# Two adjacency layers on eight cores: low parts and transposes change engine and place around the short steps

## What was changed

In a short step, ScalarE and VectorE now take q and k first and then h, VectorE makes both low parts of h (GpSimd made the second), and the transposes of P leave the step. In the step behind it (the third of the four), VectorE makes y's low parts, then both transposes of the short step's P, then `omain`; the next pair's low parts of q and k come before that step's own transposes; GpSimd makes the first low part of the attended P; and `statistics1` comes ahead of the row sums. On TensorE all of the q and k product and chunk 0 of the second phase of `wo` come before attention, and the rest of `wo` is put between and behind its two phases.

```diff
--- before.py
+++ after.py
@@ -446,11 +446,6 @@
                 pool.tensor_tensor(in_quarters(pT[1][:, e, :, :]), turned_home(g)[:, :, e, :, :].rearrange("p a c j -> p c a j"),
                                    in_quarters(f32(pT[0][:, e, :, :])), ALU.subtract).then_inc(pT_ready, 1)
 
-            def hT_lo(n, part):
-                pool.wait_ge(hi_done["ht"], count_of(n, part))
-                pool.tensor_tensor(in_quarters(hT[1][:, chunks_of(part), :]), h_chunks(part),
-                                   in_quarters(f32(hT[0][:, chunks_of(part), :])), ALU.subtract).then_inc(drained["ht"], 1)
-
             def oT_lo(g):
                 pool.wait_ge(oT_hi_done, g + 1)
                 c = g % PAIRS
@@ -482,6 +477,8 @@
                 i, c = divmod(g, PAIRS)
                 for k in output_split_in(g):
                     oT_lo(k)
+                if short(g - 1):
+                    pT_lo_of_turned(g - 2, 0)
                 if 2 <= g < 2 + DC:
                     weight_lo("wo", g - 2)
                 if g in W1_LO_STEPS:
@@ -508,8 +505,6 @@
                     scales(mv1, mv1_ready, ve1, var1_ready, rs1, rs1_ready, 1, range(NT))
                     shifts(mv1, rs1, rs1_ready, nm1, nm1_ready, 1, range(NT))
                     pool.dma_start(obias[:, :], bo.partition_broadcast(P)).then_inc(bo_loaded, 16)
-                if short(g):
-                    hT_lo(i + 1, 1)
                 if c == (3 if by_dma(g) else 1) and i >= 1 and g != FIRST_BY_DMA:
                     add_bo(i)
                 if g == 2:
@@ -635,6 +630,8 @@
                     orest_of(g - 2)
                 if g >= 1 and finished_in(g - 1):
                     hi_of_both(*finished_in(g - 1))
+                if short(g - 1):
+                    orest_of(g - 3)
                 for k in output_split_in(g):
                     if k >= PAIRS and k % PAIRS == 0:
 
@@ -668,14 +665,13 @@
                     for t in range(NT):
                         normalised(i - 2, t)
                 if short(g):
+                    hi_of_both("qk", g + 2)
                     hi_of_both("ht", i + 1)
-                    hi_of_both("qk", g + 2)
-                    orest_of(g - 2)
-                else:
+                elif not short(g - 1):
                     for k in attended_in(g):
                         orest_of(k)
-                    if c == 1 and i + 1 < NB:
-                        hi_of_both("ht", i + 1)
+                if c == 1 and i + 1 < NB and not short(g):
+                    hi_of_both("ht", i + 1)
                 if g == 2:
                     hi_of_both("adj", 0)
                 if g == LAST - 1:
@@ -685,6 +681,8 @@
                         pT_hi_of_turned(LAST_BY_DMA, e)
                 if g + 2 <= LAST and not short(g):
                     hi_of_both("qk", g + 2)
+                if short(g - 1):
+                    orest_of(g - 2)
                 if g == LAST_BY_DMA + 1:
                     oT_hi(LAST_BY_DMA - 1)
                 if g == 2 * PAIRS:
@@ -879,6 +877,8 @@
                 if 1 <= g < LAST and finished_in(g - 1):
                     drain_both(*finished_in(g - 1))
                 if short(g - 1):
+                    blocks_of(g - 1, 0)
+                    blocks_of(g - 1, 1)
                     omain_of(g - 3)
                 dve.wait_ge(score_filled, (g + 1) * 2)
                 logits(g, 0)
@@ -890,14 +890,16 @@
                     drain_both("wo", NB - 2)
                 if g == 0:
                     weight_lo("wv", 1)
-                if g - 2 in attended_in(g):
+                if g - 2 in attended_in(g) and not short(g - 1):
                     pT_lo_of_turned(g - 2, 0)
+                if short(g - 1) and i + 2 < NB:
+                    statistics1(i + 2)
                 row_sums(g, 0)
                 if g - 2 in attended_in(g):
                     pT_lo_of_turned(g - 2, 1)
                 if g == 0:
                     drain_both("qk", 1)
-                if c == 2 and i + 2 < NB:
+                if c == 2 and i + 2 < NB and not short(g - 1):
                     statistics1(i + 2)
                 if c == 3 and i >= 1:
                     statistics2(i - 1)
@@ -911,14 +913,15 @@
                     mean_variance(st1, stats1, mv1, mv1_ready, i + 2, range(NT))
                 if c == 3 and i >= 1:
                     mean_variance(st2, stats2, mv2, mv2_ready, i - 1, range(NT))
-                if by_dma(g):
-                    blocks_of(g, 0)
-                    if short(g):
-                        drain("ht", i + 1, 0)
-                    blocks_of(g, 1)
                 if short(g):
                     drain_both("qk", g + 2)
-                else:
+                    drain_both("ht", i + 1)
+                elif by_dma(g):
+                    if short(g - 1):
+                        drain_both("qk", g + 2)
+                    blocks_of(g, 0)
+                    blocks_of(g, 1)
+                if not short(g) and not short(g - 1):
                     for k in attended_in(g):
                         omain_of(k)
                 if c == 1 and i + 1 < NB and not short(g):
@@ -930,8 +933,10 @@
                 if g == LAST_BY_DMA + 1:
                     for e in range(2):
                         pT_lo_of_turned(LAST_BY_DMA, e)
-                if 1 <= g and g + 2 <= LAST and not short(g):
+                if 1 <= g and g + 2 <= LAST and not short(g) and not short(g - 1):
                     drain_both("qk", g + 2)
+                if short(g - 1):
+                    omain_of(g - 2)
                 if c == 3 and FIRST_BY_BLOCKS <= i + 2 < NB:
                     n = i + 2
                     if n > FIRST_BY_BLOCKS:
@@ -1255,11 +1260,12 @@
                     rows_phase("wo", i - 1, 0, ALL_K[:3])
                     qk_phase(g + 2, 1, ALL_K[:2])
                     rows_phase("wo", i - 1, 0, ALL_K[3:])
+                    qk_phase(g + 2, 1, ALL_K[2:])
+                    rows_phase("wo", i - 1, 1, ALL_K[:1])
                     attend_phase(g - 2, 0)
-                    qk_phase(g + 2, 1, ALL_K[2:3])
+                    rows_phase("wo", i - 1, 1, ALL_K[1:2], swapped=False)
                     attend_phase(g - 2, 1)
-                    qk_phase(g + 2, 1, ALL_K[3:])
-                    product_phase(g, 1)
+                    rows_phase("wo", i - 1, 1, ALL_K[2:], swapped=False)
                     continue
                 product_phase(g, 0)
                 if short(g):
```

## What the kernel has to compute

```python
# x: (64, 256, 512), adj: (256, 256) of zeros and ones, 8 heads of 64
h = relu(layernorm(x))
q, k, v = h @ Wq + bq, h @ Wk + bk, h @ Wv + bv
scores = q @ k.T / 8 + (1 - adj) * -1e9          # for each head
x = x + (softmax(scores) @ v) @ Wo + bo
h = relu(layernorm(x))
x = x + (adj @ h) @ W1 + b1
```

## The kernel as it stood

| | before |
|---|---|
| median of 3 runs, us | 338.15 |
| lowest run, us | 337.36 |
| profiled execution, its own time, us | 339.79 |
| its span on the slowest core, us | 338.0 |
| TensorE matmul busy, us | 326.7 (97%) |
| VectorE busy, us | 260.6 (77%) |
| ScalarE busy, us | 226.0 (67%) |
| GpSimd busy, us | 195.7 (58%) |
| chain that ended last: TensorE, VectorE, ScalarE | 73%, 10%, 8% |

### Its profile

One profiled execution on the slowest core, in us unless ns is written; L12 is line 12 of the kernel. 1 busy time (PEld: TensorE's weight loads), 2 busy tenths in 40 slices (PEclk: granted clock), 3 DMA queues, 4 the chain that ended last, 5 costly groups with the idle time before them and its releaser, 6 DMA issues.

```text
span 338.0 us, 10622 instructions; the slowest of 8 cores (335.5 to 338.0 us)
## 1 busy us (share of the span) xinstructions
PE 326.7 (97%) x4239; PEld 307.4 (91%) x4239; DVE 260.6 (77%) x722; ACT 226.0 (67%) x591; POOL 195.7 (58%) x225
## 2 busy tenths in 40 slices
PE   8999799999999999999999999999999999999996
PEld 8989799899989999899998999989998999899885
DVE  4697757697779976999588987899777974668663
ACT  2778668677887667667775678766786567765340
POOL 2174845766578736486556864488384565674340
PEclk9999999999999999999999999999999999999999
DMA  6959600000001175535944366544743351000103
GB/s 161 279 186 214 161 4 2 2 3 4 2 0 33 35 193 157 191 119 153 258 148 143 116 133 241 188 128 127 206 168 110 111 161 59 2 2 3 64 1 124
DMA packets 26073, 37.13 MB, mean 110 GB/s; under 512 B 2332, under 2 KB 17704, under 8 KB 26024
## 3 DMA queue, kind: packets, MB, share of 16 engines
q1 hardware_dynamic: 25864, 35.93, 35.8%
q0 software_dynamic: 160, 0.52, 1.6%
HBM read 21.24 MB, written 15.20 MB: 108 GB/s over the span
## 4 chain that ended last, share of the span: by engine, by line
PE 73%; DVE 10%; ACT 8%; issue 3%; DMA 2%; SPq 2%; POOL 1%; ACTq 0%; POOLq 0%; DVEq 0%
PE dense L1076 31%; PE dense L1020 21%; PE probT L1183 8%; PE score L1162 6%; DMA xr<-L_gnn_Wv 2%; ACT prob L665 2%; PE dense L1332 2%; DVE yT_lo L728 1%; SPq L312 1%; PE probT L1144 1%; ACT pT_hi L597 1%; DVE omain L835 1%; PE score L1332 1%; ACT orest L602 1%; DVE pT_lo L728 1%
## 5 line engine op out<-in xcount | busy, mean ns | idle before, releaser
L496 POOL TENSOR_TENSOR prob<-prob,rtotal 128x512 f32<-128x512 f32 x64 | 71.6, 1132 | 60.7 <-DVE rtotal L802 60.7
L665 ACT ACTIVATE prob<-logit,low 128x256 f32<-128x256 f32 x128 | 63.9, 502 | 18.9 <-DVE low L870 18.3
L1020 PE MATMUL dense<-hT_hi,wq_hi 64*128 64x256 f32 x208 | 58.4, 281 | 1.9 <-DVE qk L771 1.5
L1020 PE MATMUL dense<-hT_hi,wk_hi 64*128 64x256 f32 x208 | 58.5, 281 | 0.0
L1020 PE MATMUL dense<-hT_lo,wk_hi 64*128 64x256 f32 x208 | 57.8, 278 | 0.0
L1020 PE MATMUL dense<-hT_hi,wk_lo 64*128 64x256 f32 x208 | 57.7, 278 | 0.0
L1020 PE MATMUL dense<-hT_hi,wq_lo 64*128 64x256 f32 x208 | 57.7, 278 | 0.0
L1020 PE MATMUL dense<-hT_lo,wq_hi 64*128 64x256 f32 x208 | 57.7, 277 | 0.0
L870 DVE CUSTOM_DVE_ANT_0 logit<-score,mask 128x256 f32<-128x256 f32 x128 | 47.4, 418 | 8.8 <-PE score L1162 8.7
L602 ACT ACTIVATE orest<-probT 64x256 f32<-64x256 f32 x64 | 24.4, 381 | 32.5 <-PE probT L1183 31.6
L457 POOL TENSOR_TENSOR oT_lo<-omain,oT_hi 128x256 fp32r<-128x256 f32 x32 | 23.7, 739 | 33.0 <-ACT oT_hi L606 33.0
(11 more groups left out here) (204 smaller groups left out, 1148.4 us busy)
## 6 DMA issues: line engine op xcount, KB each, us to landing
prob_aside<-stage SPq DMA_DIRECT2D x68, 128.0 KB, 2.4
stage<-prob_aside SPq DMA_DIRECT2D x17, 512.0 KB, 3.4
xr<-x SPq DMA_DIRECT2D x7, 512.0 KB, 5.8
out<-xr SPq DMA_DIRECT2D x7, 512.0 KB, 4.6
h_aside<-h_blocks SPq DMA_DIRECT2D x16, 128.0 KB, 2.6
h<-h_aside SPq DMA_DIRECT2D x4, 512.0 KB, 5.1
stage<-L_gnn_Wq SPq DMA_DIRECT2D x4, 256.0 KB, 6.2
stage<-L_gnn_Wk SPq DMA_DIRECT2D x4, 256.0 KB, 6.6
```

What stands on the lines that cost most here:

```text
L496: pool.tensor_tensor(prob[:, e, :, :, :], prob[:, e, :, :, :], rtotal[:, e * NT:(e + 1) * NT].unsqueeze(1).unsqueeze(3).to_broadcast((P, N ...
L665: act.activation(prob[:, e, :, t, :], logit[:, e, t, :].rearrange("p (m n) -> p m n", m=NT), ACT.Exp, bias=low[:, k:k + 1], scale=-1.0, ac ...
L1020: mm = pe.matmul(accs[part][:, 0:N], (wq, wk)[part][s][own, k, cols(c)], hT_of(n // PAIRS)[m][own, k, :], start=(phase == 0 and k == 0 and ...
```

## Forecast, written ahead of the run

TensorE was taken to bound the kernel, busy 97% of the span. Waits per group falling from 0.8 to 0.5 to 0.6 us give back about 1.1 us over four groups, 338.15 to 337.0 us; 8 in 10 between 335.0 and 338.7.

## Timing with the edit

About level: a run takes 0.45% less time than it did.

| | before | after |
|---|---|---|
| median, us | 338.15 (13 runs) | 336.53 (13 runs) |
| lowest run, us | 337.36 | 335.43 |
| profiled execution, its own time, us | 339.79 | 336.32 |
| its span on the slowest core, us | 338.0 | 334.5 |
| spans of the eight cores, us | 335.5 to 338.0 | 332.4 to 334.5 |

The ratio of the times is 0.9955, 95% interval 0.9938 to 0.9973: a small gain, clear of noise, well inside 2%. Some runs of any of these kernels are slow, with the cores of one die at a granted clock of 0.82 to 0.91 where the records have it, so all ratios, and the medians given under the experiments, leave them out; the kernel before has a median of 337.79 us over its 11 other runs, where the 338.15 us of the table counts all 13.

What follows compares the result with a forecast made beforehand.

Steps and rivals of the forecast that it cites:

- the first wait: TensorE's wait of about 0.4 us for VectorE work ahead of the next q/k product; it should go.
- What bounds: Whole kernel: TensorE bounds, busy for 97% of the span and waiting little.
- two waits of about 0.4 us: Around the short steps, TensorE waits ahead of the q/k product and for P's low part ahead of attention: 3.1 us together.
- all that can be won: Both recurring TensorE waits, 1.6 + 1.5 = 3.1 us over the kernel, under 1%.
- The new wait for the output projection's operand: Output projection's last chunk needs oT_lo at about 179.7, ready at about 180.1: a new 0.4 us wait.
- Attention: Attention comes 1.4 us of TensorE work later, but P is late too; 0.1 to 0.2 us of wait stays.
- The GpSimd term: GpSimd's low part of P ahead of attention: estimated at 1.73 us, starting behind oT_lo, ending near 181.8.
- VectorE's low part: VectorE's low part of P, behind the statistics, ends near 182.3, about when TensorE arrives at attention.
- The sum: Per group of four steps, 0.8 us of waits become 0.5 to 0.6; four groups give back about 1.1 us.
- The strongest way to slower: Short step's turned P leaves 3 us later; if DRAM delays third-step attention 2 us per group, 345 us; slower chance 0.03.

## Looking back

### Why the prediction was right, and where a term was off

A short step is one whose filler product is y, the third step is the one behind it, and a group is the four steps from one third step to the next. There are four short steps and four groups.

The main cause of the gain is the new order of the third step: TensorE attends 1.4 us of its own work later, and the copies and splits of q and k go ahead of attention's output. With this alone put into the kernel before, it took 336.43 us beside 338.9 us (ratio 0.9930, interval 0.9910 to 0.9950), at least as good as the whole change (0.9955, interval 0.9938 to 0.9973). The whole change with only attention put back at its old place on TensorE took 343.57 us beside 338.1 us (ratio 1.0146). The two halves of the new order, TensorE's and that of the copies, were not measured apart. The rest of the change swaps the first wait of each group for another of about the same cost.

**What bounds.** The prediction said that TensorE bounds and that only two waits of about 0.4 us in each of four groups could be won, under 1% in all. The ratio is 0.9955, and neither wait stands in each group of the changed kernel any more. But "all that can be won" was too small: a wait also costs a restart, as the sum below shows.

**The first wait, ahead of the q and k product.** The prediction had both low parts of h ready 0.4 us before the place where TensorE had started this product, so that the wait goes. It went: in the changed kernel they ended at 171.73, and the product began without a wait at 171.90. But with one of them put back on GpSimd the changed kernel took 337.15 us beside 338.9 us, ratio 0.9954, the same. The wait that returned (0.28 us) mostly hid the one behind it. Making this wait vanish was worth almost nothing by itself.

**The new wait for the output projection's operand.** The prediction saw it: two transposes ahead of `omain` make `oT_lo` late, and chunk 3 waits 0.4 us. It measured 0.36 us in each of the four groups, on every core. With `omain` put ahead of the transposes it disappeared, and in three groups a wait of 0.35 us ahead of attention took its place, because the same VectorE program leads there as well.

**Attention.** The prediction left 0.1 to 0.2 us of waiting for P in each group. There is none that recurs; three of eight cores have one wait each, told below. The GpSimd term was mis-sized: 1.73 us, taken from the low part of h in the kernel before, where it overlapped a VectorE subtraction; it took 1.29 us in the changed kernel. VectorE's low part was the later one all the same, as forecast, and TensorE came 0.25 us behind it.

**The sum.** The prediction had 0.8 us of waits per group falling to 0.5 or 0.6 us, a gain of about 1.1 us in all. They fell to 0.36 us, as no wait for P was left. Two terms were not in the sum. A wait costs more than its idle time: the eight matmuls behind one took 0.73 us in place of 0.47 us, so one wait fewer gives back about 0.26 us more. And a new stall of 0.17 us stands where the output projection waits for y's low parts. From start to start of the matmuls the losses of a group fell from 1.30 to 0.77 us, 0.53 us in place of the predicted 0.2 to 0.3 us. Four groups make about 2.0 us on the middle core. On the slowest core, which the metric takes, the ratio of 0.9955 is worth 1.5 us; the median over all runs fell by 1.62 us, to 336.53 us where 337.0 us was forecast. So the mechanism was right and the total near, but the total is near in part by luck: left-out terms of both signs partly cancel.

**Steps that the prediction did not have.** `statistics1` now stands ahead of the row sums and VectorE's low part of P, and it waits for a load of x. On two of the eight cores of the profiled execution that load came late once. VectorE's timeline on the slowest core (7):

```profile
216.91 1.29 DVE L744 BATCH_NORM_STATS2 st<-xr 128x6 f32<-128x512 f32 x2 [1.38 <-DMA xr<-x]
```

TensorE then waited 1.2 us for the low part of P, and 0.7 us on core 3, where VectorE had stood 0.9 us for x. Core 1 waited 0.6 us, from another cause: there P came back late from DRAM, and ScalarE's copy of its high part stood 0.81 us for it:

```profile
277.49 1.15 ACT L592 ACTIVATE pT_hi<-stage 128x512 fp32r<-128x512 f32 x2 [0.81 <-DMA stage<-prob_aside]
```

Five cores had no such wait. Putting `statistics1` back took the waits for x ahead of attention away and still made the middle steps (12 to 28) 1.0 us longer. How much the late transfers cost the median stays open. In the kernel before VectorE waited 1.1 us for x in a third step too, on one core, and in its runs the slowest core lies 0.7 to 1.1 us above the middle one, in those of the changed kernel 1.3 us.

**The strongest way to slower.** The prediction named the turned P of the short step that leaves 3 us later. No wait of TensorE followed from that P in any of the four groups. The way through DRAM became tighter, though: ScalarE stood 0.2 to 0.8 us for P once on four of the eight cores, and on none in the kernel before; with `omain` put ahead of the transposes, and so P's copy later still, it did on all eight.

### What to carry to other kernels

When the engine that bounds waits for a late operand, first look for work of its own that can stand ahead of that use; here 1.4 us of matmuls moved in front of attention, with q and k copied and split first, did more than all the work moved between the other engines. Count waits along one program: two waits that come from the same backlog hide each other, and taking away the first exposes the second (an `oT_lo` wait of 0.36 us became an attention wait of 0.35 us). A wait that is gone from the list may still cost something; the length of a group (39.1, 38.6 us) tells. Charge a wait with the restart of the matmul pipeline as well, here about 0.26 us beside 0.4 us of idle time.

### What the runs showed of the hardware

GpSimd and VectorE slow each other when both subtract two SBUF tensors. The same 128x512 low part of h took GpSimd 1.73 us in the kernel before, where it began while VectorE's was running, with 0.58 us of it left. With the second part of h put back on GpSimd in the changed kernel it took 1.28 us; it began when VectorE's had only 0.12 us left. VectorE's own took 0.81 us before and 0.69 us there. By tile, first the kernel before (core 3), then the changed kernel with the second part on GpSimd (core 4; durations in ns, least, middle, most):

```profile
L783 DVE TENSOR_TENSOR hT_lo<-h,hT_hi x4: 805/805/807, 134.4 to 251.7; 128x512 fp32r<-128x512 f32 x4
L451 POOL TENSOR_TENSOR hT_lo<-h,hT_hi x4: 1720/1725/1745, 134.7 to 252.0; 128x512 fp32r<-128x512 f32 x4
```

```profile
L451 POOL TENSOR_TENSOR hT_lo<-h,hT_hi x4: 1282/1284/1285, 133.0 to 249.0; 128x512 fp32r<-128x512 f32 x4
```

A VectorE transposition, with one input, does not do this. GpSimd's scaling of P in the kernel before took 1.41 us beside a subtraction and 1.04 us beside a transposition (core 3):

```profile
180.66 0.67 DVE L810 TENSOR_TENSOR pT_lo<-stage,pT_hi 128x512 fp32r<-128x512 f32 x1
182.72 0.68 DVE L820 STREAM_TRANSPOSE stage<-prob 128x512 f32<-128x512 f32 x1
```

```profile
180.82 1.41 POOL L496 TENSOR_TENSOR prob<-prob,rtotal 128x512 f32<-128x512 f32 x1 [1.49 <-DVE rtotal L802]
182.67 1.04 POOL L496 TENSOR_TENSOR prob<-prob,rtotal 128x512 f32<-128x512 f32 x1 [0.44 <-DVE rtotal L802]
```

The Trainium skill, "SBUF — State Buffer", section "SBUF: two separate sides", says that a VectorE operation with two SBUF inputs and a GpSimd operation share one pair of ports as an exclusive lock, so that the later one is blocked. These rows agree in kind: GpSimd began 0.23 us behind VectorE, 0.58 us before its end, and took 0.44 us longer. VectorE's subtraction in turn began at 173.53, 0.26 us before GpSimd was through with the scaling of P, and took 0.12 us longer. The Trainium skill, "GPSIMD Engine Reference", section "4.1 Engine selection", has two-input elementwise work about twice as slow on GpSimd as on VectorE; the trace agrees, with 1.28 against 0.69 us when neither is held up by more than the 0.12 us above.

The other finding was the restart cost of TensorE behind a wait: about 0.26 us beside the idle time, the same for eight matmuls of attention (0.73 us in place of 0.47) and six of the output projection (0.97 in place of 0.70).
